# Weight splits in halves, query scores ahead of the first solve step, and half of the probabilities placed by VectorE, in a six-stage fp32 block kernel

## The edit

- The splits of `a0q`, `a0k`, `a0v`, `a1q`, `a1k` and `a1v` are done in two halves of 128x1024, in two successive slots. `x1o` is split behind the last chunk of f0 and not in slot 24, with other slots of the weight store; `a1o` moves from slot 28 to 32, the sign weight from 29 to 33.
- The blocks of sequences 2 and 3 of the probabilities are transposed by VectorE from `ex` straight to their place in `p_bd`; VectorE transposes the other two (64 partitions) into `pT`, and ScalarE copies these two.
- In a0 TensorE issues the query scores (`score_qk`) ahead of the first solve step instead of the fourth, and the key projection moves behind that step. VectorE does the softmax shift between the second and third update, the key rotation behind the third, and the probabilities between the fourth and fifth. ScalarE does the exponentials and the place copies earlier.
- In slot 0 VectorE transposes the next queries and keys ahead of the probabilities.

```diff
@@ -70,19 +70,25 @@
          ("gate0", QUANT, (0,)), ("gate1", QUANT, (1,)), ("gate2", QUANT, (2,)),
          ("up0", QUANT, (3,)), ("up1", QUANT, (4,)), ("down0", QUANT, (5,)), ("up2", QUANT, (13,)),
          ("down1", QUANT, (6,)), ("down2", QUANT, (7,)),
-         ("x1q", SPLIT, (8, 9)), ("x1kv", SPLIT, (0,)), ("x1o", SPLIT, (11, 12)),
-         ("a1q", SPLIT, (1, 10)), ("a1k", SPLIT, (2, 3)), ("a1v", SPLIT, (4, 5)), ("a1o", SPLIT, (6, 7)),
+         ("x1q", SPLIT, (8, 9)), ("x1kv", SPLIT, (0,)), ("x1o", SPLIT, (1, 2)),
+         ("a1q", SPLIT, (11, 12)), ("a1k", SPLIT, (10, 3)), ("a1v", SPLIT, (4, 5)), ("a1o", SPLIT, (6, 7)),
          ("sign", SIGN, (13,))]
 UNIT = {name: j for j, (name, _, _) in enumerate(UNITS)}
 SLOTS = 14
 FUSE_SLOTS = (10, 11, 12)
 
-SIGN_AT, ALPHA_AT = 29, 30
-PREPARE_AT = {1: ["a0q"], 2: ["a0k"], 3: ["a0v"], 4: ["a0o"],
-              ("f0", 1): ["x1q"], 24: ["x1o"],
-              25: ["a1q"], 26: ["a1k"], 27: ["a1v"], 28: ["a1o"], SIGN_AT: ["sign"]}
+SIGN_AT, ALPHA_AT = 33, 34
+WHOLE, FIRST_HALF, SECOND_HALF = slice(0, 2048), slice(0, 1024), slice(1024, 2048)
+PREPARE_AT = {1: [("a0q", FIRST_HALF)], 2: [("a0q", SECOND_HALF)], 3: [("a0k", FIRST_HALF)], 4: [("a0k", SECOND_HALF)],
+              5: [("a0v", FIRST_HALF)], 6: [("a0v", SECOND_HALF)], 7: [("a0o", WHOLE)],
+              ("f0", 1): [("x1q", WHOLE)], ("f0", 3): [("x1o", WHOLE)],
+              25: [("a1q", FIRST_HALF)], 26: [("a1q", SECOND_HALF)], 27: [("a1k", FIRST_HALF)], 28: [("a1k", SECOND_HALF)],
+              29: [("a1v", FIRST_HALF)], 30: [("a1v", SECOND_HALF)], 32: [("a1o", WHOLE)], SIGN_AT: [("sign", WHOLE)]}
 KV_IN_F0 = 5
-SPLIT_ORDER = [name for name, how, _ in UNITS if how == SPLIT and name != "x0q"]
+BLOCKS_BY_ACT, BLOCKS_BY_DVE = (0, 1), (2, 3)
+IN_HALVES = ("a0q", "a0k", "a0v", "a1q", "a1k", "a1v")
+SPLIT_ORDER = [name for name, how, _ in UNITS if how == SPLIT and name != "x0q"
+               for _ in range(2 if name in IN_HALVES else 1)]
 
 QUARTERS = 4
 FIRST = "x0q"
...
@@ -356,7 +363,7 @@
             elif name == "x1kv":
                 eng.wait_ge(gu_mm, MT * (TILES // CHUNK - 1) + KT)
             elif name == "x1o":
-                eng.wait_ge(down_mm, TILES)
+                eng.wait_ge(gu_mm, MT * TILES // CHUNK)
             elif stage == "a1" or name == "sign":
                 eng.wait_ge(gu_mm, MT * TILES // CHUNK)
                 eng.wait_ge(down_mm, TILES)
...
@@ -538,7 +545,7 @@
                     if name.endswith("kv"):
                         dst, r = slot_mem(slots[0])[:, 0:1024], r[:, 0:1024]
                     else:
-                        dst = slot_mem(slots[0])
+                        dst, r = slot_mem(slots[0])[:, cols], r[:, cols]
                     nc.scalar.activation(dst, r, ACT.Copy).then_inc(w_hi, 1)
                 else:
                     act.wait_ge(sign_done, 1)
...
@@ -595,7 +602,7 @@
                         act.wait_ge(pv_mm, a)
                     else:
                         act.wait_ge(p_cleared, 1)
-                    for b in range(BPT):
+                    for b in BLOCKS_BY_ACT:
                         rows = slice(S * b, S * (b + 1))
                         last = nc.scalar.activation(p_bd[rows, :, rows], heads(pT)[rows, :, :], ACT.Copy)
                     last.then_inc(p_ready, 1)
...
@@ -667,24 +674,24 @@
                     nc.scalar.activation(silu_table[:], neg_half[:], ACT.Silu)
                     return
                 next_lk(g, 1)
+                exponentials(g)
+                next_lk(g, 2)
                 quant_quarter(*BESIDE_SOLVE[quarter_at(g, 2)])
-                next_lk(g, 2)
-                quant_quarter(*BESIDE_SOLVE[quarter_at(g + 1, 0)])
                 take_k(g + 1)
-                exponentials(g)
                 take_a(g + 2)
                 take_q(g + 1)
+                place_p(g)
                 normalise(g + 3)
-                place_p(g)
                 take_v(g + 1)
+                quant_quarter(*BESIDE_SOLVE[quarter_at(g + 1, 0)])
 
             def slot(g):
                 split_o(g - 1)
                 if is_attn(g):
                     exponentials(g)
                 if g != SIGN_AT:
-                    for name in PREPARE_AT.get(g, ()):
-                        prepare(name)
+                    for name, cols in PREPARE_AT.get(g, ()):
+                        prepare(name, cols)
                 if not before_solve(g):
                     take_v(g + 1)
                 take_a(g + 2)
...
@@ -819,18 +826,22 @@
                 if q + 1 < len(BESIDE_SOLVE):
                     clip_quarter(q + 1, *BESIDE_SOLVE[q + 1])
 
-            def prepare(name):
+            def prepare(name, cols=WHOLE):
                 j = UNIT[name]
                 _, how, slots = UNITS[j]
                 r = raw[:, j % 2, :]
                 if how == SPLIT:
-                    dve.wait_ge(w_hi, SPLIT_ORDER.index(name) + 1)
+                    dve.wait_ge(w_hi, SPLIT_ORDER.index(name) + 1 + (cols is SECOND_HALF))
                     dve.wait_ge(w_ready, j)
                     if name.endswith("kv"):
                         hi, lo, r = slot_mem(slots[0])[:, 0:1024], slot_mem(slots[0])[:, 1024:2048], r[:, 0:1024]
                     else:
-                        hi, lo = slot_mem(slots[0]), slot_mem(slots[1])
-                    nc.vector.tensor_tensor(lo, r, hi.bitcast(F32), ALU.subtract).then_inc(w_ready, 1)
+                        hi, lo, r = slot_mem(slots[0])[:, cols], slot_mem(slots[1])[:, cols], r[:, cols]
+                    last = nc.vector.tensor_tensor(lo, r, hi.bitcast(F32), ALU.subtract)
+                    if cols is FIRST_HALF:
+                        step(last)
+                    else:
+                        last.then_inc(w_ready, 1)
                 elif how == SIGN:
 
                     wait_landed(dve, j)
...
@@ -1022,7 +1033,16 @@
                 step(nc.vector.tensor_reduce(den[:, 0, :], e, AX_X, ALU.add))
                 step(nc.vector.reciprocal(rden[:, 0, :], den[:, 0, :]))
                 step(nc.vector.tensor_tensor(e, e, per_head(rden[:, 0, :]), ALU.mult))
-                nc.vector.transpose(pT, ex[:, 0, :]).then_inc(p_T, 1)
+                copied = slice(0, S * len(BLOCKS_BY_ACT))
+                nc.vector.transpose(pT[copied, :], ex[copied, 0, :]).then_inc(p_T, 1)
+                if attn_index(g):
+                    dve.wait_ge(pv_mm, attn_index(g))
+                else:
+                    dve.wait_ge(p_cleared, 1)
+                for b in BLOCKS_BY_DVE:
+                    rows = slice(S * b, S * (b + 1))
+                    last = nc.vector.transpose(p_bd[rows, :, rows], e[rows, :, :])
+                last.then_inc(p_direct, 1)
 
             def make_l(g):
 
...
@@ -1077,17 +1097,17 @@
                 rotate_q(g + 1)
                 split_o(g - 1)
                 solve_step(g, 1)
+                causal_shift(g)
+                solve_step(g, 2)
                 rotate_k(g + 1)
                 take_rest(g + 1)
+                stats_next(g)
                 quarter_beside_solve(g, 1)
-                solve_step(g, 2)
+                solve_step(g, 3)
+                probabilities(g)
+                solve_step(g, 4)
+                take_a(g + 2)
                 quarter_beside_solve(g, 2)
-                stats_next(g)
-                solve_step(g, 3)
-                causal_shift(g)
-                solve_step(g, 4)
-                probabilities(g)
-                take_a(g + 2)
 
             def slot(g):
                 residual(g - 2)
...
@@ -1098,22 +1118,27 @@
                     split_a(f)
                 if g == ALPHA_AT + 1:
                     take_alpha()
+                if g == 0:
+                    take_q(g + 1)
+                    take_k(g + 1)
                 if is_attn(g):
                     probabilities(g)
                 if g == 3 * TILES:
                     f0_residual(g - 1)
                 rotate_q(g + 1)
-                take_q(g + 1)
+                if g:
+                    take_q(g + 1)
                 if g + 1 in A0:
                     take_rest(g + 1)
                 rotate_k(g + 1)
-                take_k(g + 1)
+                if g:
+                    take_k(g + 1)
                 if g + 1 not in A0:
                     take_rest(g + 1)
                 take_a(g + 2)
                 stats_next(g)
-                for name in PREPARE_AT.get(g, ()):
-                    prepare(name)
+                for name, cols in PREPARE_AT.get(g, ()):
+                    prepare(name, cols)
                 for f in f1_at(g, F1_STATS):
                     ln_stats(f)
                 for f in f1_at(g, F1_SIGN):
...
@@ -1481,6 +1506,7 @@
                     return
                 a = attn_index(g)
                 pe.wait_ge(p_ready, a + 1)
+                pe.wait_ge(p_direct, a + 1)
                 if a:
                     pe.wait_ge(o_lo_ready, a)
                 if a == 2 * TILES:
```

(16 more changed lines are left out.)

## The program it belongs to

```python
def reference(x, ctx_512, ...):
    x = x + _L0_xattn_ref(_layernorm(x), ctx_512, Wq, Wkv_expand, Wout)   # x0: keys and values from the context
    x = x + _L0_attn_ref(_layernorm(x), Wq, Wk, Wv, Wb, bb, Wo)           # a0: delta attention, below
    x = x + _L0_ffn_ref(_layernorm(x), ...)                               # f0: silu(x@fp8(gate)) * (x@fp8(up)) @ fp8(down)
    x = x + _L1_xattn_ref(_layernorm(x), ctx_512, ...)                    # x1: as x0
    x = x + _L1_attn_ref(_layernorm(x), qkv_w, qkv_b, ...)                # a1: softmax(q k^T + alibi) v
    x = x + _L1_ffn_ref(_layernorm(x), weight, bias)                      # f1: one product with sign(weight)*alpha
    return x

def _L0_attn_ref(hidden_states, Wq, Wk, Wv, Wb, bb, Wo):
    q, k = _rope(q, k)
    s = where(strict, einsum('bihd,bjhd->bhij', k, k) * scale, -inf)
    p = softmax(s)                         # 0 in the first row
    L = p * beta[..., None]
    u = solve_triangular(L + eye(T), v, lower=True)
    sc = where(causal, einsum('bihd,bjhd->bhij', q, k) * scale, -inf)
    return einsum('bhij,bhjd->bihd', softmax(sc), u).reshape(B, T, HID) @ Wo
```

## Baseline

| | before |
|---|---|
| median of 3 runs | 729.65 us |
| profiled execution, own time | 726.88 us |
| its span | 725.0 us |
| granted TensorE clock, mean | 0.984 |
| TensorE (PE) busy | 668.6 us, 92% |
| VectorE (DVE) busy | 552.9 us, 76% |
| ScalarE (ACT) busy | 358.4 us, 49% |
| GpSimd (POOL) busy | 138.3 us, 19% |

### Its profile

One profiled execution on the slowest core, in us unless ns is written; L12 is line 12 of the kernel. 1 busy time (PEld: TensorE's weight loads), 2 busy tenths in 40 slices (PEclk: granted clock), 3 DMA queues, 4 the chain that ended last, 5 costly groups with the idle time before them and its releaser, 6 DMA issues.

```text
span 725.0 us, 27730 instructions
## 1 busy us (share of the span) xinstructions
PE 668.6 (92%) x12388; PEld 552.7 (76%) x12388; DVE 552.9 (76%) x1031; ACT 358.4 (49%) x632; POOL 138.3 (19%) x202
## 2 busy tenths in 40 slices
PE   7789999899898999987789999998999899999986
PEld 6667787677786877776689999997777687877865
DVE  5799977788987988966395454557999897788767
ACT  4466554636645546445393433443765434333432
POOL 4223221120110210200001010111243312322123
PEclk9899999999999999998999999999999999999999
DMA  8323100001200011010130030020330000000001
GB/s 291 101 92 125 63 3 7 7 5 61 62 4 3 13 53 61 5 61 13 50 117 30 1 117 1 5 74 4 123 126 7 1 2 3 3 2 17 16 30 59
DMA packets 16629, 32.91 MB, mean 45 GB/s; under 512 B 2048, under 2 KB 2176, under 8 KB 16512
## 3 DMA queue, kind: packets, MB, share of 16 engines
q1 hardware_dynamic: 15856, 29.95, 12.3%
q0 software_dynamic: 512, 1.05, 0.6%
q10 hardware_dynamic: 144, 0.15, 0.1%
HBM read 29.05 MB, written 2.10 MB: 43 GB/s over the span
## 4 chain that ended last, share of the span: by engine, by line
PE 68%; DVE 12%; issue 8%; ACT 6%; DMA 3%; POOL 2%; SPq 0%; DVEq 0%; ACTq 0%; POOLq 0%
PE ps L1621 12%; PE ps L1238 10%; PE ps L1240 10%; PE ps L1242 9%; PE ps L1457 9%; PE ps L1635 6%; PE ps L1497 3%; ACT p_bd L600 2%; PE ps L1270 2%; PE ps L1386 2%; PE ps L1407 2%; PE ps L1374 1%; DMA ctx_raw<-ctxT 1%; DVE ex L1024 1%; DVE den L1022 1%
## 5 line engine op out<-in xcount | busy, mean ns | idle before, releaser
L490 POOL TENSOR_SCALAR norm<-mean_var 128x1 f32<-128x1 f32 x48 | 28.5, 594 | 421.5 <-DVE mean_var L857 420.7
L1238 PE MATMUL ps<-wt,a_hi 128*128 128x512 f32 x252 | 105.1, 417 | 2.2 <-issue 2.1
L1242 PE MATMUL ps<-wt,a_lo 128*128 128x512 f32 x252 | 101.2, 402 | 0.0
L1240 PE MATMUL ps<-wt,a_hi 128*128 128x512 f32 x252 | 101.2, 401 | 0.0
L600 ACT ACTIVATE p_bd<-sc 32x512 f32<-32x512 f32 x128 | 80.2, 626 | 16.2 <-DVE sc L1025 15.1
L1457 PEld LDWEIGHTS ps<-solve 32*32 32x32 f32 (+2 forms) x5120 | 66.0, 107 | 24.9 <-issue 17.0
L1621 PE MATMUL ps<-a_hi,wt 128*128 128x256 f32 x320 | 80.3, 291 | 3.8 <-DVE sc L1193 3.8
L1457 PE MATMUL ps<-solve 32*32 32x64 f32 (+3 forms) x5120 | 72.8, 209 | 10.3 <-issue 6.4
L1621 PE MATMUL ps<-a_lo,wt 128*128 128x256 f32 x320 | 79.3, 284 | 0.0
L558 ACT ACTIVATE xn<-xres,norm 128x512 f32<-128x512 f32 x48 | 39.1, 815 | 64.7 <-POOL norm L496 64.6
L1621 PEld LDWEIGHTS ps<-a_hi,wt 128*128 128x128 f32 x320 | 61.6, 192 | 5.1 <-DVE sc L1193 4.4
(11 more groups left out here) (136 smaller groups left out, 1436.0 us busy)
## 6 DMA issues: line engine op xcount, KB each, us to landing
raw<-gate_w SPq DMA_DIRECT2D x3, 1024.0 KB, 5.2
raw<-up_w SPq DMA_DIRECT2D x3, 1024.0 KB, 5.4
raw<-down_w SPq DMA_DIRECT2D x3, 1024.0 KB, 5.4
raw<-a_wqkv SPq DMA_DIRECT2D x3, 1024.0 KB, 5.3
raw<-x_wo SPq DMA_DIRECT2D x2, 1024.0 KB, 6.1
raw<-a_wo SPq DMA_DIRECT2D x2, 1024.0 KB, 5.3
out<-xres SPq DMA_DIRECT2D x8, 256.0 KB, 2.0
xres<-x SPq DMA_DIRECT2D x1, 1280.0 KB, 11.0
```

Source lines behind the costliest of these rows:

```text
L490: nc.gpsimd.tensor_scalar(norm[:, b, 0:1], mean_var[:, b, 1:2], EPS, None, ALU.add).then_inc(pool_step, 1)
L1238: nc.tensor.matmul(dst, hi(k), w_hi_of(k), start=(k == 0), stop=False)
L1240: nc.tensor.matmul(dst, hi(k), w_lo_of(k), start=False, stop=False)
L1242: last = nc.tensor.matmul(dst, lo(k), w_hi_of(k), start=False, stop=(k == nk - 1))
```

## Measured

Run time went up by 3.0%.

The kernel after takes 752.27 us (median, 748.87 to 753.84) against 730.49 us (726.56 to 733.41) for the kernel before beside it: a ratio of 1.0296, with an interval of 1.0234 to 1.0358. The profiled execution has a span of 752.0 us, against 725.0 us. It was the longest timed execution of the kernel after (753.84 us), and that of before nearly the shortest (726.88 us), so the 27 us between the traces are more than the 21.8 us between the medians.

What follows compares the result with a forecast made beforehand. VectorE was taken to set the pace in both cross-attention stages, with TensorE and VectorE nearly full in delta attention. Terms of +4, +4, -3, +2 and +1 us summed to +8 us, 738 us, range 723 to 750.

Steps and rivals of the forecast that it cites:

- First cross-attention stage: Slots 1 to 6 at 11.2 us each: slots 1 to 4 lose 0.3 us each, 5 and 6 about 2; +4 us in all.
- The term for the placement: Two blocks placed by VectorE at about 0.71 us each: 1.42 us more VectorE time in each of 32 attention slots.
- Slot 0, from whose new order about 1 us was to come back: First cross-attention stage: the reordered slot 0 gives about 1 us back.
- Delta attention: TensorE and VectorE nearly full; probabilities before the last solve update and the later key rotation: +0.5 us a slot, +4 us.
- The wait that was named: Delta attention: next slot's key scores wait on the last solve update, before which the probabilities, now 3.8 us, stand.
- Second cross-attention stage: Slots 24, 29 and 30 get lighter: -3 us.
- The output split at the end of the feed-forward stage: End of the feed-forward stage: the output split delays the next queries and keys, +2 us.
- Self-attention: The sign and output weights fall into self-attention slots: +1 us.
- The way to a faster kernel: Shorter chain, even splits, earlier scores remove most of 11.2 us TensorE waits; transposes vanish in solve waits: near 720 us; faster 0.17.

## Afterwards

### Why the prediction was right in its direction and wrong in its size

Predicted were 738 us (723 to 750) and a slower kernel; measured were 752.27 us, 21.8 us over the kernel before's 730.49, where 8 us were forecast.

**The main cause** is VectorE's time for placing two of the four blocks of probabilities. With all four blocks again copied by ScalarE and everything else as in the kernel after, the kernel took 722.0 us beside 733.5 us for the kernel before; with the placement alone put into the kernel before it took 760.9 us. So the placement costs 27 to 30 us, and the rest of the change gives back some 11. The forecast had no such gain, and a far too small loss. Without the placement the traces have their gains in the cross-attention stages: slots 1 to 6 took 59.7 us instead of 62.2, and slots 24 to 30 73.7 instead of 82.3.

**In the cross-attention slots it is the engine's time, not its place in the chain.** The two transposes, of 32 partitions each, take 1.42 us together, and the transpose that remains isn't shorter on 64 partitions (0.70 us) than on 128 (0.71). With the two moved behind the transposes of the next queries and keys, the slots stayed at 11.5 us, where about 10.3 us would have meant a cost of the chain. VectorE's queue leaves no room there: it was busy for 66.98 us of 69.77 in slots 1 to 6 (first row) and for 77.94 of 81.78 in slots 24 to 30 (second row), and in all TensorE waited 17.8 us for the transposed keys, where it was 6.2 us before. In slots 32 to 34 (third row) it was not full, with 42.02 us of 49.69:

```profile
core 0: us, PE busy (x) PEld busy (x) DVE busy (x) ACT busy (x) POOL busy (x), PEclk, DMA share, GB/s
37.04:106.81 69.77, 62.60 (x1158) 49.77 (x1159) 66.98 (x108) 31.63 (x54) 14.75 (x22) 0.94 0.16 51
513.15:594.93 81.78, 71.91 (x1368) 57.41 (x1367) 77.94 (x126) 36.08 (x61) 17.84 (x27) 1.00 0.17 53
610.92:660.61 49.69, 45.02 (x638) 35.16 (x637) 42.02 (x64) 15.19 (x21) 16.92 (x18) 0.97 0.01 2
```

The Trainium skill says in Vector Engine (DVE) Microarchitecture Reference, section "The reshape front-end and per-opcode configuration", that the transpose sustains one element per cycle per lane. The trace agrees in that the time doesn't fall with the partitions: 512 elements a partition took 0.70 to 0.71 us on 32, 64, 96 and 128 partitions alike. The Trainium skill's Perfetto Trace Analysis, section "Optimizing Scalar/DVE Operations", says that with VectorE saturated, moving some work to ScalarE may make sense; the placement goes the other way, and the 30 us between 752.3 and 722.0 us are in line with that.

**First cross-attention stage: right cause, term too small.** Forecast were 11.2 us for each of slots 1 to 6, of which 1.42 us for the placement, and +4 us in all. The slots lasted 11.4 to 11.7 us, and the stretch grew from 62.2 to 69.8 us. The term for the placement was mis-sized: 1.42 us of transposes lengthened a slot by 1.74 us (10.92 to 12.66 us in a slot with a split and 8.72 to 10.47 us in one without, with the placement alone), since instructions that had started under the end of the one before no longer do. Half a subtraction took 1.20 us and not 1.14. Slot 0, from whose new order about 1 us was to come back, took 15.4 us and 15.1 before; the new order does save 1.5 us, as with the placement and the old order it took 16.9. Slot 7, into which the whole output split moved, had no term in the sum; it was 2.0 us longer, and 0.8 us in another kernel whose code is the same up to there.

**Delta attention: right number, cause partly put in the wrong edit.** Forecast were +4 us, half a microsecond a slot, for the new order and the placement together; measured were 202.5 to 207.5 us. With the new order and no block placed by VectorE it took 202.9 us, so the new order alone costs nothing, and the 4.6 us beyond that are the placement's. The wait that was named shows: TensorE's next key scores waited 8.3 us in all for VectorE's solve updates, behind which the probabilities now stand. The new order is worth something only with the placement: then it took 208.8 us and the old one 212.3.

**Second cross-attention stage: the gain didn't come.** Forecast were -3 us, measured 82.3 to 81.8 us. At the forecast's 11.2 us a slot the seven slots would have taken 78.4 us; they took 11.7 us each, so the same term of the placement was too small here. With the placement in both, the new schedule saves 10.8 us there (92.6 to 81.8 us), and with the new schedule in both, the placement costs 8.1 (73.7 to 81.8). The output split at the end of the feed-forward stage was forecast at +2 us. The stretch from the last solve to slot 24 did grow by 2.0 us, but no run shows that the split is the reason: it took 178.7 us with this split in it and no block placed by VectorE, and 180.2 us with the split taken out of it and the placement left in.

**Self-attention: the step that failed most.** Forecast was +1 us for the sign and output weights, and there was no term for the placement. Slots 31 to 39 with the end took 10.2 us more (8.5 + 0.5 in slots 31 to 34, -1.9 in 35 to 38, 3.1 at the end). Slots 31 to 34 show why:

| slots 31 to 34 | us |
|---|---|
| kernel before | 56.7 |
| kernel before with the placement | 56.7 |
| kernel after with the old weight schedule | 56.7 |
| kernel after | 65.7 |
| kernel after with one block by VectorE | 62.9 |
| kernel after with no block by VectorE | 63.1 |

In the old schedule TensorE was busy for 56.2 of these 56.7 us, and the placement cost nothing. The moved weights are what failed: not 1 us but 9.0 with the placement (56.7 to 65.7), and 6.4 against the kernel before without it. Of the 9.0 us, 1.9 are in slot 32 with the output split, 3.2 in slot 33 with the sign weight and 3.9 in slot 34. With them in place the slots have become sensitive to VectorE as well: with one block less by VectorE, slots 31 to 34 were 0.7 us shorter each, about a transpose. In slot 34, with 19.3 us, GpSimd's sums of 2.39 and 1.59 us now stand beside the first norm of the last stage. Doing the sums behind that norm didn't shorten it (19.5 us); TensorE then waited 4.5 us for them. Which part of the slot is the sums' was not isolated.

Over the whole kernel the weight schedule about cancels: it saves 10.8 us in slots 24 to 30 and costs 9.0 in slots 31 to 34, and with the old schedule put back the kernel took 755.7 us. So it is a step that the forecast had wrong, but not what makes the kernel slower.

**TensorE's clock: a part that the sum didn't have.** In the last stretch of the kernel after, TensorE, 3.88 us busy of 6 (first row), was granted 0.54 and then 0.61 for 8 us, between the two levels of 1.2 and 2.4 GHz:

```profile
718.00:724.00 6.00, 3.88 (x20) 2.98 (x19) 3.21 (x5) 1.79 (x4) 0.58 (x1) 1.00 0.13 45
724.00:728.00 4.00, 2.58 (x7) 1.48 (x6) 3.79 (x8) 1.26 (x2) 0.00 (x0) 0.54 0.00 0
728.00:732.00 4.00, 3.92 (x11) 3.16 (x12) 2.11 (x4) 0.00 (x0) 2.39 (x4) 0.61 0.19 66
```

The stretch took 28.7 us, and 25.6 us before at a clock of 1.00. Not all of the 3.1 us is the clock's: with one block placed by VectorE it took 26.6 us, also at 1.00.

Over an execution the granted clock was 0.966 to 0.973 after and 0.972 to 0.986 before; 0.960 to 0.971 with the placement alone, 0.977 to 0.988 with one block placed by VectorE and 0.976 to 0.979 with none. It is lower in the kernels with two blocks, but it doesn't simply follow the number of blocks. It is not the main cause: slots 24 to 30 ran at 1.00 in the kernel after (the second row of the first table of stretches) and still lasted 11.6 to 11.8 us. Its share of the 21.8 us was not isolated.

**The way to a faster kernel** was named as the shorter chain to `p_bd`, even splits and earlier scores, at near 720 us. Without the placement the kernel indeed took 722 us; but the shorter chain was what had to be left out for it, and the added transposes did not vanish in VectorE's waits of the solve, as they cost 4.6 us there. No gain of the shorter chain shows in the medians: with one block placed by VectorE the kernel took 727.6 us, 5.6 us more than with none.

### What to carry to other kernels

Cost a move between engines by the receiving engine's period in each stage, not by its busy share: 1.42 us of extra VectorE work lengthened a slot by 1.74 us where VectorE already set the pace, and cost nothing in four slots where TensorE was full (56.7 us with and without it). Once other edits had brought more work into these four slots, one block by VectorE more or less made 0.7 us a slot. So a cost of nothing holds only for the schedule that it was measured in. Splitting a transpose of 128 partitions into parts on fewer partitions doesn't divide its time (0.70 to 0.71 us each), so placing by parts multiplies it. When several edits come together, take each out alone: here a gain of 11 us was hidden under a loss of 30.

### What was unexpected of the hardware

Two transposes more in a full queue of VectorE cost more than their own durations: together 1.42 us, they added 1.56 us between the neighbours (2.19 us against 0.63) and 1.74 us to the slot. The first of them lengthened a cross-attention slot by 1.04 us (9.97 to 11.01) and the second by 0.71 (to 11.72). Over the whole kernel it was the other way round: the first block moved to VectorE cost 6 us (722.0 to 727.6) and the second 25 us (to 752.3), though both have the same duration of 0.71 us. Why the first is so cheap is open.
